# Masked attention segment: normalised and routed rows both made on VectorE, mask bias ahead of the reciprocal, two context buffers, last scatters late

### What is the reference?

```python
x = x + L0_attn(layernorm(x))                  # linear attention
x = x + L0_xattn(layernorm(x), ctx, ctx)       # segment 0
x = x + L0_ffn(layernorm(x))
x = x + L1_attn(layernorm(x))                  # segment 1
x = x + L1_xattn(layernorm(x), ctx, ctx, mask) # segment 2: the masked one
x = x + L1_ffn(layernorm(x))                   # 8 experts, top 1

def L1_xattn(query, key, value, mask):
    q, k, v = query @ Wq / scale, key @ Wk / scale, value @ Wv   # per head
    scores = where(mask == 0, -1e9, q @ k.T)
    return softmax(scores) @ v @ Wu + bu

def L1_ffn(h):
    route = softmax(h @ router_w + router_b)
    e = argmax(route)                          # one expert per token
    a, g = split(h @ w1[e]); return (silu(a) * g @ w2[e]) * max(route)
```

### Which lines change?

In the masked segment the normalised rows `xn` move from GpSimd to VectorE, right behind the score maxima; the router's rows `route_xn` move from ScalarE to VectorE, at the end of its iteration, as a subtract and multiply, and GpSimd's product and shift for them are gone. The mask bias is made ahead of the reciprocal. The context rows `cn` get two buffers with a semaphore each, and each load is issued one tile earlier (the other cross segment uses them too). TensorE transposes the context rows first and, in the masked segment, the normalised rows last. After the last tile the scatter stands behind GpSimd's other work of the iteration.

```diff
 @block.sync
-    wait(sp, s["t_done"], t + before + 5)
-    sp.dma_start(cn[:, :], ctx_in[col(t + 5), ...]).then_inc(s["ctx_in"], 16)
+    wait(sp, s["t_done"], t + before + 4)
+    sp.dma_start(cn[1 - q][:, :], ctx_in[col(t + 5), ...]).then_inc(s[f"ctx_in{1 - q}"], 16)
 @block.vector, behind the score maxima
+    if live(t + 6) and at(t + 6, seg).route:
+        wait(dve, s["t_done"], t + 5)
+        layernorm_scale(nc, dve, nc.vector, k, tile_of(t + 6, seg), ln, xn[r % 2][:, :], ready_at=t + 7
+                        ).then_inc(ln["normed"], 1)
     bn_aggr (route), bn_stats (next rows)
+    dve.wait_ge(s["mask_in"], 32 * (n + 5)); nc.vector.tensor_scalar(mb[r % 2], mi, ...).then_inc(s["mb"], 1)
     reciprocal, ot = ps_o * rden, bn_aggr (next rows)
-    dve.wait_ge(s["mask_in"], 32 * (n + 5)); nc.vector.tensor_scalar(mb[r % 2], mi, ...).then_inc(s["mb"], 1)
     x = x + ps_y, bn_stats (route)
+    if routed(t - 1, seg):
+        dve.wait_ge(s["rpow"], n)
+        wait(dve, s["rt_done"], n - 1)
+        nc.vector.tensor_scalar(xn2[:, :], k.x[:, col(n - 1), :], mv[:, 0:1], mv[:, 1:2],
+                                ALU.subtract, ALU.mult).then_inc(s["rxn"], 1)
     the router's grouped work (four of every eight iterations)
 @block.gpsimd
-    if routed(t - 15, seg): scatter
+    if routed(t - 15, seg) and t < total: scatter()
     km, route_ve, route_mv (pow)
-    tensor_tensor(pr2, mv[:, 0:1], mv[:, 1:2], ALU.mult)
     tensor_copy(k.xr[:, n - 1, MEAN:RSTD + 1], mv)
-    tensor_tensor(sh, minus, pr2, ALU.mult).then_inc(s["rshift"], 1)
     x = x + bias, ln_ve, ln_r (pow)
-    layernorm_scale(...)
+    if not at(t + LEAD, seg).route: layernorm_scale(...)
+    if routed(t - 15, seg) and t >= total: scatter()
 @block.scalar
-    nc.scalar.activation(xn2[:, :], k.x[:, col(n - 1), :], ACT.Identity, bias=shift2[q][:, 0:1],
-                         scale=mv2[q][:, 1:2]).then_inc(s["rxn"], 1)
 @block.tensor
-    transpose xn; transpose cn -> t_done; transpose route_xn; transpose mx
+    transpose cn; (other segments: transpose xn -> t_done); transpose route_xn; transpose mx;
+    (masked segment: transpose xn -> t_done)
```

More of the change, by code:

```diff
@@ L438, in layernorm_rstd, with layernorm_scale @@
     nc.gpsimd.tensor_tensor(ln["r"][:, :], ln["ve"][:, :], ln["half"][:, :], ALU.pow).then_inc(ln["rstd"], 1)
-def layernorm_scale(nc, pool, k, n, ln, out, ready_at):
-    pool.wait_ge(ln["rstd"], ready_at)
-    return nc.gpsimd.tensor_scalar(out, k.x[:, col(n), :].rearrange("p a d -> p (a d)"), ln["mv"][:, 0:1],
+def layernorm_scale(nc, eng, ops, k, n, ln, out, ready_at):
+    eng.wait_ge(ln["rstd"], ready_at)
+    return ops.tensor_scalar(out, k.x[:, col(n), :].rearrange("p a d -> p (a d)"), ln["mv"][:, 0:1],
                                    ln["r"][:, 0:1], ALU.subtract, ALU.mult)
@@ L664, in softmax_attention @@
         minus = sb("ln_minus", [P, 1])
-        cn = sb("cn", [P, D]) if cross else None
+        cn = [sb(f"cn{i}", [P, D]) for i in range(2)] if cross else None
         CN, XN, MT, RT = 0, P, 2 * P, 3 * P
@@ L684, in softmax_attention @@
             mv2 = [sb(f"route_mv{i}", [P, 2]) for i in range(2)]
-            ve2, pr2 = sb("route_ve", [P, 1]), sb("route_product", [P, 1])
-            shift2 = [sb(f"route_shift{i}", [P, 1]) for i in range(2)]
+            ve2 = sb("route_ve", [P, 1])
             lg, lgb, eq, df, ex, cand, iota8, r1 = (sb("route_" + n, [P, GROUP, E]) for n in (
@@ L705, in softmax_attention @@
                  "visit_done", "max_done", "max_mid", "max_low", "exp_done", "av_done", "rden", "norm_done", "y_done", "biased", "x_done"] + [
-                 "rstats", "rmv", "rve", "rpow", "rprod", "rshift", "rtail", "rxn", "rt_done", "l_done", "lg_sb", "order",
-                 "ex_out", "ranks", "rk_sb", "scattered", "totals"] * route + ["ctx_in"] * cross + ["mask_in", "mb"] * masked
+                 "rstats", "rmv", "rve", "rpow", "rtail", "rxn", "rt_done", "l_done", "lg_sb", "order",
+                 "ex_out", "ranks", "rk_sb", "scattered", "totals"] * route + ["ctx_in0", "ctx_in1"] * cross + ["mask_in", "mb"] * masked
         s = {n: k.sem(f"{tag}_{n}") for n in names}
@@ L780, in _, with body @@
             def _(sp):
-                def body(t, before, first, masked):
+                def body(t, q, before, first, masked):
                     if not isinstance(t, int) or 0 <= t + 5 < nt:
-                        if not isinstance(t, int) or t + 5 > 0:
-                            wait(sp, s["t_done"], t + before + 5)
+                        if not isinstance(t, int) or t + 5 > 1:
+                            wait(sp, s["t_done"], t + before + 4)
                         elif before:
                             sp.wait_ge(s["t_done"], first)
-                        sp.dma_start(cn[:, :], ctx_in[col(t + 5), :, :].rearrange("a p d -> p (a d)")).then_inc(s["ctx_in"], 16)
+                        sp.dma_start(cn[1 - q][:, :], ctx_in[col(t + 5), :, :].rearrange("a p d -> p (a d)")
+                                     ).then_inc(s[f"ctx_in{1 - q}"], 16)
                     if masked and (not isinstance(t, int) or 0 <= t + 4 < nt):
@@ L793, in body @@
                                          ).then_inc(s["mask_in"], 16)
-                pipeline(sp, nt, 6, lambda t: body(t, 0, 0, False))
-                pipeline(sp, nt, 6, lambda t: body(t, off, nt, True))
+                pipeline_pairs(sp, nt, 6, lambda t, q: body(t, q, 0, 0, False))
+                pipeline_pairs(sp, nt, 6, lambda t, q: body(t, q, off, nt, True))
             @block.vector
@@ L855, in body @@
                                            ).then_inc(ln["stats"], 1)
+                    if masked and live(t + 4) and at(t + 4, seg).mask_in is not None:
+                        dve.wait_ge(s["mask_in"], 32 * (n + 5))
+                        nc.vector.tensor_scalar(mb[r % 2][:, :, :, :], mi[:, :, :].unsqueeze(2).broadcast_to([P, 2, NPQ, S]), 0.0, MASKED,
+                                                ALU.is_equal, ALU.mult).then_inc(s["mb"], 1)
                     if live(t + 1):
@@ L867, in body @@
                         layernorm_var(nc, ln)
[L868 to L871, removed]
                     if live(t):
@@ L881, in body @@
                         nc.vector.bn_stats(rst[:, :], k.x[:, col(n), :].rearrange("p a d -> p (a d)")).then_inc(s["rstats"], 1)
+                    if routed(t - 1, seg):
+                        mv = mv2[(r + 1) % 2]
+                        dve.wait_ge(s["rpow"], n)
+                        wait(dve, s["rt_done"], n - 1)
+                        nc.vector.tensor_scalar(xn2[:, :], k.x[:, col(n - 1), :].rearrange("p a d -> p (a d)"), mv[:, 0:1], mv[:, 1:2],
+                                                ALU.subtract, ALU.mult).then_inc(s["rxn"], 1)
                     if grouped(t, seg):
@@ L978, in body, with scatter @@
                         late_constants()
-                    if routed(t - 15, seg):
+                    def scatter():
                         m = n - 15
@@ L985, in body @@
                             in_=k.xr[:, m, :], in_offset=None).then_inc(s["scattered"], 16)
+                    if routed(t - 15, seg) and t < total:
+                        scatter()
                     if live(t + 5):
@@ L993, in body @@
                     if routed(t - 1, seg):
-                        mv, sh = mv2[(r + 1) % 2], shift2[(r + 1) % 2]
+                        mv = mv2[(r + 1) % 2]
                         pool.wait_ge(s["rmv"], n)
@@ L999, in body @@
                         pool.wait_ge(s["rpow"], n)
-                        nc.gpsimd.tensor_tensor(pr2[:, :], mv[:, 0:1], mv[:, 1:2], ALU.mult).then_inc(s["rprod"], 1)
                         nc.gpsimd.tensor_copy(k.xr[:, n - 1, MEAN:RSTD + 1], mv[:, :]).then_inc(s["rtail"], 1)
-                        pool.wait_ge(s["rprod"], n)
-                        nc.gpsimd.tensor_tensor(sh[:, :], minus[:, :], pr2[:, :], ALU.mult).then_inc(s["rshift"], 1)
                     if live(t + 6):
@@ L1013, in body @@
                         nc.gpsimd.tensor_tensor(ln["r"][:, :], ln["ve"][:, :], ln["half"][:, :], ALU.pow).then_inc(ln["rstd"], 1)
-                        wait(pool, s["t_done"], t + 6)
-                        layernorm_scale(nc, pool, k, tile_of(t + LEAD, seg), ln, xn[(r + 1) % 2][:, :], ready_at=t + LEAD + 1
-                                        ).then_inc(ln["normed"], 1)
+                        if not at(t + LEAD, seg).route:
+                            wait(pool, s["t_done"], t + 6)
+                            layernorm_scale(nc, pool, nc.gpsimd, k, tile_of(t + LEAD, seg), ln, xn[(r + 1) % 2][:, :],
+                                            ready_at=t + LEAD + 1).then_inc(ln["normed"], 1)
+                    if routed(t - 15, seg) and t >= total:
+                        scatter()
                 run(pool, body, mid.engines["pool"](pool), 2 * GROUP - 1)
@@ L1088, in body @@
```

(16 more changed lines are left out.)

### What does the profiler show before the change?

The page is one execution under the profiler, slowest core; times in us unless marked ns, Lnnn a source line. Parts: engine busy times, 40 slices in busy tenths (PEclk is TensorE's granted clock), DMA queues, the critical chain, the costliest instruction groups (busy, mean ns, idle before and its releaser), DMA issues. The chain is left out here.

```text
span 1560.3 us, 71977 instructions
## 1 busy us (share of the span) xinstructions
PE 1402.8 (90%) x26267; PEld 1116.5 (72%) x26268; DVE 1138.4 (73%) x3609; ACT 1020.0 (65%) x2827; POOL 929.9 (60%) x2279
## 2 busy tenths in 40 slices
PE   5999699999979999999999998888888885599997
PEld 3777488888844444458888886677767774599997
DVE  5888488888868787768988896677777775344443
ACT  6999387777757787878777785566666664123332
POOL 3554577776623343347776775678888886344443
PEclk9999699999999999999999999999999997799999
DMA  7993000000000000000000001011111110477774
GB/s 200 392 398 136 10 21 21 21 21 21 21 2 0 0 0 0 0 1 4 4 4 5 4 10 26 25 31 39 39 36 39 39 38 27 151 224 229 231 223 145
DMA packets 85358, 110.70 MB, mean 71 GB/s; under 512 B 33682, under 2 KB 62501, under 8 KB 85102
## 3 DMA queue, kind: packets, MB, share of 16 engines
q1 hardware_dynamic: 80494, 98.01, 20.1%
q0 software_dynamic: 4320, 8.53, 1.5%
q10 hardware_dynamic: 288, 0.50, 0.1%
HBM read 63.34 MB, written 44.12 MB: 69 GB/s over the span
## 5 line engine op out<-in xcount | busy, mean ns | idle before, releaser
L828 DVE TENSOR_REDUCE sx_mx<-sx_ps_s 128x8 f32<-128x512 f32 x384 | 253.8, 692 | 118.0 <-PE sx_ps_s L1173 111.5
L1034 ACT ACTIVATE sx_pt<-sx_ps_s 128x512 f32<-128x512 f32 x384 | 228.9, 598 | 160.7 <-PE sx_ps_s L1173 136.6
L858 DVE RECIPROCAL sx_rden<-sx_ps_o 128x128 f32<-128x128 f32 x192 | 183.3, 955 | 17.7 <-PE sx_ps_o L1225 16.7
L989 POOL TENSOR_TENSOR sx_km<-sx_kt,const_sb 128x128 f32<-128x128 f32 x384 | 146.1, 402 | 74.7 <-ACT sx_kt L1058 34.4
L1434 PE MATMUL sx_ps_s<-w1t,ffn_xdt 128*128 128x512 f32 x384 | 176.6, 596 | 0.0
L443 POOL TENSOR_SCALAR sx_xn<-x_sb,sx_ln_mv,sx_ln_r 128x128 f32<-128x128 f32 x192 | 153.9, 801 | 34.1 <-POOL sx_ln_r L1013 33.9
L1067 ACT ACTIVATE sx_qm<-sx_ps_j,sx_qb,const_sb 128x128 f32<-128x128 f32 x384 | 155.7, 465 | 0.0
L1081 ACT ACTIVATE sx_xct<-sx_ps_m 128x256 f32<-128x256 f32 (+3 forms) x203 | 96.2, 474 | 72.0 <-PE sx_ps_m L1245 55.6
L1156 PE MATMUL sx_ps_s<-sx_km,sx_qm 32*128 32x128 f32 x3072 | 141.6, 299 | 0.0
L1220 PE MATMUL sx_ps_o<-sx_pt,sx_vz 128*32 128x64 f32 x6144 | 125.8, 220 | 3.8 <-issue 2.8
L1225 PE MATMUL sx_ps_o<-sx_pt,const_sb 128*32 128x128 f32 x3072 | 125.2, 274 | 1.4 <-issue 1.0
(11 more groups left out here) (252 smaller groups left out, 3835.3 us busy)
## 6 DMA issues: line engine op xcount, KB each, us to landing
exp_w1b<-in_L_ffn_w_dram SPq DMA_DIRECT2D x71, 512.0 KB, 3.9
x_sorted<-no_row SPq DMA_DIRECT2D x1, 34320.0 KB, 95.4
sx_cn<-in_ctx_dram SPq DMA_DIRECT2D x128, 64.0 KB, 2.1
exp_xg<-x_sorted SPq DMA_DIRECT2D x71, 66.0 KB
sx_mi<-in_mask_BxSxS_ik_dram SPq DMA_DIRECT2D x128, 32.0 KB
out_dram<-exp_y,exp_token POOLq DMA_INDIRECT x71, 4.3
x_sorted<-x_sb,place POOLq DMA_INDIRECT x64, 2.4
x_sb<-in_x_dram SPq DMA_DIRECT2D x1, 512.0 KB, 5.4
```

The source lines that it names most:

```text
L828: nc.vector.tensor_reduce(mx[:, 2 * hf:2 * hf + 2, 0:4], ps_s[:, 2 * hf:2 * hf + 2, 0:256].rearrange("p j (c x) -> p j c x", x=S), axis=AX ...
L858: nc.vector.reciprocal(rden[:, :], ps_o[:, P:2 * P]).then_inc(s["rden"], 1)
L989: last = nc.gpsimd.tensor_tensor(km[(r + 1) % RING][:, b, :, :], kt[:, b, :].unsqueeze(1).broadcast_to([P, NPQ, S]), kmask.unsqueeze(2).br ...
L1034: nc.scalar.activation(pt[r % 2][:, 2 * hf:2 * hf + 2, :, :, :].rearrange("p j b h q -> p j (b h q)"), ps_s[:, 2 * hf:2 * hf + 2, 256:512] ...
```

### How long did it take before?

| What | Value |
|---|---|
| median of the runs | 1551.34 us |
| the profiled execution's own time, and its span | 1562.28 us, 1560.3 us |
| first and last mask bias (L870) of the masked segment | 936.2 us, 1298.6 us |
| busy from 1150 to 1200 us (masked): PE, DVE, ACT, POOL | 43.25, 37.73, 32.30, 44.26 of 50 us |
| busy from 620 to 800 us (segment 1): PE, DVE, ACT, POOL | 174.14, 147.72, 143.29, 106.90 of 180 us |
| granted TensorE clock in both stretches | 1.00 and 0.98 |
| last scatter begins | 1336.23 us |

### What did the forecast say?

The prediction took two loops, VectorE's bias with TensorE's visit and GpSimd's work, to bound the masked segment. Saving 22 to 25 us over 63 tiles, plus perhaps 1 us at the end, gave 1527 us, range 1513 to 1541.

### Faster or slower?

Change in run time: -2.7%.

The changed kernel took 1512.2 us (median of four runs, 1509.82 to 1516.1). Beside it on the same chip the kernel before took 1552.76 us; the ratio is 0.9728, 95% interval 0.9709 to 0.9747, so the change is worth about 42 us by the ratio (the two medians differ by 40.6).

What follows compares the result with a forecast made beforehand.

Steps and rivals of the forecast that it cites:

- Two loops of about the same length bound the segment, the bias loop and GpSimd: Masked segment: VectorE's maxima, reciprocal, bias and TensorE's visit form one loop, GpSimd's work during scatters another; 5.75 us a tile.
- TensorE's wait for the bias goes: Masked segment: with the bias ahead of 0.95 us of reciprocal, TensorE's wait of 0.5 to 0.75 us a tile should go.
- A saving of 0.35 to 0.4 us a tile over all 63 tiles, 22 to 25 us: Masked segment: new period of 5.15 to 5.3 us, taken to save 22 to 25 us over 63 tiles.
- TensorE alone would allow about 4.85 us: Masked segment: the period TensorE's own work would permit, about 4.85 us a tile, once its waits shrink.
- VectorE becomes the limit where the grouped work falls: Masked segment: VectorE needs about 5.1 us a tile on average, more with the router's grouped work, where TensorE waits.
- Most of the wait on the context load goes with the second buffer: Masked segment: the second context buffer removes most of TensorE's 6.3 us wait on the context load.
- About 1 us from the shorter end: After the last tile: late scatters and the shorter routed chain give perhaps 1 us; fifteen scatters still issue in turn.
- The way to slower, VectorE stalling behind GpSimd's power for the routed rows: Masked segment: VectorE stalls about 0.8 us an iteration, period 5.9 us, time about 1567 us; chance of slower 0.05.

### Why the time fell, and why it fell further than forecast

**The main cause.** In the masked segment TensorE opened nearly every visit by waiting for the mask bias (54 waits in 64 tiles), and VectorE made that bias only behind its reciprocal (0.95 us) and the product after it. That closed a loop through both engines: visit, maxima, reciprocal, bias, next visit. In 60 of the 63 tiles of the old kernel TensorE's visit began 0.14 to 0.16 us after the bias was done. Moving the bias ahead of the reciprocal opens it. TensorE's wait for the bias went from 40.3 us to nothing, and the stretch from first to last bias from 362.4 to 317.1 us. With the bias put back behind the reciprocal and all else as changed, the kernel took 1573.47 us, 1.1% more than before the change; with the bias moved alone in the old kernel it took 1528.54 us, 1.8% less, about 27 of the 42 us. That is the larger part of the gain, and the place of the bias is shown as its cause from both sides.

**The second bound.** Moving the bias alone stops at 5.57 us a tile once the scatters run, because GpSimd's own list of work is that long, and TensorE then waits 29.4 us for the normalised rows. Taking row work from GpSimd lifts this: the 47 tiles with scatters go from 259.4 to 242.3 us. Of this some 11 us are there already when `xn` is still made on GpSimd and the routed rows on VectorE; that these rows brought them is argued, since that kernel also has another order of TensorE's transposes and later scatters. Some 6 came with `xn` (which costs 2 us back in the first 16 tiles; the full times with it on VectorE and on GpSimd, 1512.2 and 1516.4 us, do not differ clear of their intervals). Without the early bias the same relief, with the row work it puts on VectorE, costs time (the 1573.47 us above). So the relief needs the early bias; the early bias gives its 27 us without it.

One tile of VectorE in the changed kernel, from its timeline, with TensorE's next visit as the last row:

```profile
1153.95 1.32 DVE L828 TENSOR_REDUCE sx_mx<-sx_ps_s 128x8 f32<-128x512 f32 x2
1155.31 0.17 DVE L841 TENSOR_TENSOR sx_mx<-sx_mx 128x16 f32<-128x16 f32 x1
1155.52 0.17 DVE L843 TENSOR_TENSOR sx_mx<-sx_mx 128x16 f32<-128x16 f32 x1
1155.61 0.43 DVE L443 TENSOR_SCALAR sx_xn<-x_sb,sx_ln_mv,sx_ln_r 128x128 f32<-128x128 f32 x1
...
1156.23 0.27 DVE L862 TENSOR_SCALAR sx_mb<-sx_mi 128x256 bf16<-128x256 int32 x1
1156.42 0.94 DVE L866 RECIPROCAL sx_rden<-sx_ps_o 128x128 f32<-128x128 f32 x1
...
1157.39 0.39 PE L1134 MATMUL sx_ps_s<-sx_mb,sx_twice 64*128 64x256 bf16 x4
```

The bias is done at 1156.50, 0.89 us before TensorE needs it and 2.55 us into the tile, though `xn` now stands ahead of it. In the old order it was done 3.5 us into the tile (1147.40 to 1150.92 below), and with `xn` ahead of it and the reciprocal too it is done at 4.0 (1152.24 to 1156.20 in a tile of the kernel with the bias put back, which takes 5.99 us a tile). The same stretch in the kernel before:

```profile
1147.40 1.32 DVE L828 TENSOR_REDUCE sx_mx<-sx_ps_s 128x8 f32<-128x512 f32 x2 [2.01 <-PE sx_ps_s L1173]
...
1150.66 0.26 DVE L870 TENSOR_SCALAR sx_mb<-sx_mi 128x256 bf16<-128x256 int32 x1
```

Point by point, what the prediction said:

- *Two loops of about the same length bound the segment, the bias loop and GpSimd.* Right: with the bias moved alone GpSimd set the pace at 5.57 us a tile, and with GpSimd relieved and the bias late the bias loop did, at 5.99.
- *TensorE's wait for the bias goes.* Right: from 40.3 us to none.
- *A saving of 0.35 to 0.4 us a tile over all 63 tiles, 22 to 25 us.* This is the step that failed. It took the new period (5.15 to 5.3 us) from 5.55, the pace of the old kernel at its steadiest, though the sum had begun with the mean of 5.75; and it put the same new period on every tile, the router's grouped work included. The sum does not come out as written either: from 5.55 that period saves 0.25 to 0.4 us, 16 to 25 us in all, and from the mean 0.45 to 0.6, 28 to 38 us. The 47 tiles with scatters came out as forecast in their new period, 242.3 / 47 = 5.16 us, but from 5.71, so they saved 26 us and not some 17. The first 16 have neither scatters nor grouped work, and went from 5.86 to 4.67 us: 19 us where the sum had 6. They were slow in the old kernel because VectorE took 3.85 us in the mean there from the maxima to the end of the bias, against 3.5 in a steady tile. Together that is 45 us in the two profiles, some 20 more than the sum had; by the ratio the gain was 42 us, some 17 more.
- *TensorE alone would allow about 4.85 us.* Too high. In the first stretch TensorE has hardly any idle time left, 49.96 of 50 us busy, at 4.7 us a tile, and even that is no floor: with the bias moved alone the first seven tiles took 4.13 to 4.46 us. The first stretch of the changed kernel:

```profile
950.00:1000.00 50.00, 49.96 (x1389) 42.15 (x1386) 46.52 (x146) 32.56 (x87) 29.13 (x79) 1.00 0.13 33
```

- *VectorE becomes the limit where the grouped work falls.* Right in part. Eight periods in a row of the changed kernel are 5.36, 5.47, 5.51, 4.73, 4.73, 4.77, 4.74 and 5.19 us. The four long ones have the grouped work; in the first and the third TensorE is idle for 0.94 and 0.37 us, in the other two it shows as busy throughout, as in the four short ones. Over the segment TensorE waits 5.7 us for the grouped work. The two row operations cost 0.42 and 0.33 us beside the 0.34 assumed.
- *Most of the wait on the context load goes with the second buffer.* Wrong, though without weight in the outcome: the wait was 8.3 us before and 6.5 after, and with one buffer put back the time stayed (ratio 0.9730 against 0.9728). The load stands behind the mask loads in SyncE's queue, and they wait for the bias.
- *About 1 us from the shorter end.* Not seen. From the last step of the maxima to the experts' first rows it is 38.7 us before (1302.94 to 1341.59) and 39.4 after (1257.58 to 1296.99): the last scatters still follow one another on GpSimd.
- *The way to slower, VectorE stalling behind GpSimd's power for the routed rows.* Did not come about: in the changed kernel the routed rows on VectorE show no idle time ahead of them from 1050 to 1250 us. With `xn` on GpSimd as well, that wait is there, 10.0 us in the same window. The 1567 us named for this way do not follow from its period of 5.9: over 63 tiles that is 9 us more than 5.75 or 22 more than 5.55, about 1561 or 1573.

### What carries over to other kernels?

When an engine waits for a small product of another, look at where in the other's fixed order that product is made; moving 0.27 us of work ahead of the 0.95 us reciprocal, which it does not need, was most of this gain. Before summing a saving, cut the stretch at the points where its bounds change (here the start of the scatters), and take the old period of each part from the same rows as the new one. A second buffer helps only if the load can also be issued earlier: in a queue that issues in order, see whose wait stands ahead of it.

### What did the runs show of the hardware?

In these traces two operations of VectorE took longer beside a wide one of GpSimd. In the kernel before, the mask bias took 0.26 to 0.28 us beside GpSimd's narrow operations and 0.37 to 0.54 us, 0.44 in the mean, in the eight tiles in which it began while GpSimd was adding the bias rows. One of each kind, from the timeline of the kernel before:

```profile
1150.66 0.26 DVE L870 TENSOR_SCALAR sx_mb<-sx_mi 128x256 bf16<-128x256 int32 x1
```

```profile
977.20 0.45 POOL L1007 TENSOR_TENSOR x_sb<-x_sb,bias_rows 128x128 f32<-128x128 f32 x1
977.30 0.51 DVE L870 TENSOR_SCALAR sx_mb<-sx_mi 128x256 bf16<-128x256 int32 x1
```

In the old loop the tiles that ended with such a bias took 6.0 to 6.4 us instead of 5.5; the bias itself accounts for 0.1 to 0.3 us of that, and the rest was lost elsewhere. So it is a small part of why the mean was 5.75. In the changed kernel `xn`, which runs beside `km` on GpSimd, takes 0.42 us, and the routed rows, the same operation on tiles of the same size mostly beside operations of one column, 0.33. The Trainium skill ("SBUF — State Buffer", section "Who interferes with whom") says that VectorE and GpSimd share a pair of SBUF ports, and that of two operations that need it the later one "fully blocks". The trace agrees for the bias: in the eight tiles its delay, 0.11 to 0.28 us, is what GpSimd's addition still had to run, 0.22 to 0.38 us, less 0.10 to 0.12. For `xn` it does not: `xn` mostly starts 0.07 to 0.09 us into the first of two products of about 0.4 us each and is only 0.1 us late, so it is not blocked fully, and there the measurement decides. No run here varied this overlap by itself, so the ports as its cause are not shown by these runs.
